# One-hots of the unmerged quads of a sparse product: compared in bf16 on VectorE, scaled on ScalarE

**Profile.** How to read it: one execution, slowest core, us unless ns; L and a number is a source line. 1 busy time by engine, 2 the same in 40 slices (tenths; PEclk the granted TensorE clock), 3 DMA queues, 4 the chain that set the end, 5 groups by cost and what they waited for, 6 DMA issues and landing times.

```text
span 4284.7 us, 86928 instructions
## 1 busy us (share of the span) xinstructions
PE 3093.9 (72%) x20226; PEld 2625.3 (61%) x20227; DVE 3335.8 (78%) x10596; ACT 1535.6 (36%) x4545; POOL 2718.9 (63%) x2771
## 2 busy tenths in 40 slices
PE   6969968995996799656456666656556554698888
PEld 4948857884886688655455555555555553354544
DVE  7979989998999899877777777877667666465665
ACT  6948926861883589000000000000000004454543
POOL 0066656656566566677677777777777775776640
PEclk9989989998998899998788888888888887888999
DMA  0011111111111111232432212222122123599993
GB/s 10 0 45 42 41 38 47 41 39 44 40 43 40 41 43 40 64 102 62 117 86 52 53 52 52 53 53 53 52 53 53 52 61 85 52 120 121 133 136 143
DMA packets 150574, 263.10 MB, mean 61 GB/s; under 512 B 48655, under 2 KB 101182, under 8 KB 145182
## 3 DMA queue, kind: packets, MB, share of 16 engines
q0 software_dynamic: 88000, 180.40, 22.9%
q1 hardware_dynamic: 7074, 51.86, 2.9%
q10 hardware_dynamic: 55228, 27.70, 2.3%
HBM read 195.73 MB, written 64.05 MB: 61 GB/s over the span
## 4 chain that ended last, share of the span: by engine, by line
POOL 27%; DVE 25%; issue 19%; PE 16%; DVEq 6%; DMA 6%; POOLq 0%; ACT 0%; ACTq 0%; SPq 0%
POOL arena L558 23%; DVE arena L828 8%; PE ps_app L1164 5%; DVE arena L796 4%; POOL arena L574 4%; DVE arena L751 3%; PE ps_val L1125 3%; DVEq L802 3%; DMA scores<-arena 2%; DMA arena<-combined_rows,idx 2%; DVE arena L758 2%; PE ps_app L1210 2%; PE ps_idx L1122 2%; DVEq L796 1%; DVEq L828 1%
## 5 line engine op out<-in xcount | busy, mean ns | idle before, releaser
L1164 PE MATMUL ps_app<-arena 128*128 x11520 | 1646.7, 304 | 813.9 <-DVE arena L828 408.3
L1164 PEld LDWEIGHTS ps_app<-arena 128*128 128x128 f32 x11520 | 1534.5, 215 | 935.2 <-issue 932.6
L558 POOL DMA_INDIRECT arena<-in_emb,arena x1175 | 1190.0, 1013 | 856.5 <-issue 344.0
L828 DVE TENSOR_TENSOR arena<-arena,ps_app 128x256 f32 x2880 | 1187.4, 412 | 341.2 <-PE ps_app L1164 291.7
L796 DVE TENSOR_SCALAR arena<-iota_r,arena 128x256 f32<-128x256 f32 x2880 | 1196.5, 417 | 234.2 <-issue 213.5
L558 POOL DMA_INDIRECT arena<-h_rows,arena x1175 | 1132.1, 964 | 376.5 <-issue 372.9
L1312 ACT ACTIVATE arena<-arena 125x128 bf16<-125x128 bf16 x3360 | 1065.5, 570 | 200.7 <-DVE arena L749 200.7
L1367 ACT ACTIVATE arena<-arena 128x128 f32 x70 | 20.6, 295 | 1869.1 <-ACTq L1360 1867.7
L1125 PE MATMUL ps_val<-arena 125*128 125x288 bf16 x3600 | 640.9, 287 | 0.0
L1122 PE MATMUL ps_idx<-arena 125*128 125x288 bf16 x2400 | 496.1, 288 | 42.9 <-ACT arena L1312 42.3
L574 POOL DMA_INDIRECT arena<-combined_rows,idx x400 | 387.5, 969 | 182.9 <-issue 116.7
(11 more groups left out here) (224 smaller groups left out, 2003.5 us busy)
## 6 DMA issues: line engine op xcount, KB each, us to landing
scores<-arena SPq DMA_DIRECT2D x32, 1280.0 KB, 18.0
arena<-in_emb,arena POOLq DMA_INDIRECT x1175
arena<-h_rows,arena POOLq DMA_INDIRECT x1175
scores<-arena SPq DMA_DIRECT2D x8, 1130.5 KB, 21.8
arena<-combined_rows,idx POOLq DMA_INDIRECT x400, 14.6
h_rows<-arena ACTq DMA_DIRECT2D x7, 896.0 KB, 4.8
combined_rows<-arena ACTq DMA_DIRECT2D x7, 896.0 KB
arena<-in_emb ACTq DMA_DIRECT2D x6, 896.0 KB
```

What stands on the lines that cost most here:

```text
L558: pool.indirect_dma_start(out=gath[:, at:at + D], out_offset=None, in_=table[:, :], in_offset=bass.IndirectOffsetOnAxis(ap=idx_s[:, TG0[k] ...
L828: ins = dve.tensor_tensor(part, part, ps_app[n][:, u, :], ALU.add)
L1164: ins = pe.matmul(ps_app[b][:, u, r * P:r * P + P], hot[:, b, u, r * P:r * P + P], gath[:, bass.ds(offs[u], D)], start=True, stop=True)
```

**Old kernel.**

| what | us |
|---|---|
| time, median of 3 runs (4292.88 to 4308.22) | 4302.93 |
| profiled execution, its own time | 4286.47 |
| profiled execution, its span | 4284.7 |
| VectorE busy | 3335.8 (78%) |
| TensorE busy | 3093.9 (72%) |
| GpSimd busy | 2718.9 (63%) |
| ScalarE busy | 1535.6 (36%) |

**Computes.**

```python
h = emb                      # [12501, 128] f32
acc = emb
for _ in range(2):
    h = jax.ops.segment_sum(adj_val[:, None] * h[adj_col], adj_row, num_segments=12501)
    acc = acc + h
graph = acc / 3
combined = graph[items] + item_features[items]      # then attention over 50 places per session
scores = (12 * l2norm(sess_emb)) @ l2norm(graph).T  # [1024, 12501]
```

**Patch.** In quads 48 to 71 of chunks 0 to 3 (every quad up to 57, the odd ones from 58 on, and all 24 in chunk 3) VectorE compares an iota with the row numbers of four tiles in one bf16 instruction, and ScalarE multiplies the result by the edge values, tile by tile, into the f32 one-hot. Ranking's base picks on ScalarE, one loop before, are now issued between these scalings, eight ahead of their use. Ranking's and the permutation's buffers are laid over each other in another order, which makes room for the new buffers.

```diff
+LEAD = 8
+LATE = 48
...
+        row_b = view(TILE0[K - 1] // 2, [TILE0[K - 1]], BF16)
+        hit = view(2 * R * W // 2, [2, R, W], BF16)
...
+        iota_rw = sb("iota_rw", [P, R, W], BF16)
...
+        def by_scalar(k, q):
+            if not isinstance(q, int) or k >= K - 1 or q < LATE:
+                return False
+            return q % 2 == 1 or k + 2 >= K or q < QUADS[k] - SPREAD
...
+            pool.iota(iota_rw[:], [[1, R], [0, W]], base=0, channel_multiplier=0, **kw).then_inc(s_const, 1)
...
+                if k < K - 1:
+                    dve.tensor_copy(row_b[:, at], word)
                 link(dve.tensor_copy(row_s[:, at], word))
...
+            def make_hits(k, q, t, n):
+                rows_of = row_b[:, bass.ds(t, W)].unsqueeze(1).to_broadcast([P, R, W])
+                wait(dve, s_scaled_hit, scaled_after(k, q - 2))
+                dve.tensor_tensor(hit[:, n], iota_rw[:], rows_of, ALU.is_equal).then_inc(s_hit, 1)
...
+                scaled = ahead and by_scalar(k, i + (h + 2))
+                if scaled:
+                    make_hits(k, i + h + 2, t + 2 * W, n)
                 dve.wait_ge(s_mm, mm_base[k] + i + h + 1)
                 for u in range(W):
...
-                    if ahead:
+                    if ahead and not scaled:
                         last = make_hot(t + 2 * W + u, n, u)
-                if ahead:
+                if ahead and not scaled:
                     last.then_inc(s_hot, 1)
...
-                pe.wait_ge(s_hot, mm_base[ph] + at + i + h + 1)
+                if by_scalar(ph, i + h):
+                    pe.wait_ge(s_scaled_hit, scaled_after(ph, i + h))
+                else:
+                    pe.wait_ge(s_hot, hot_after(ph, at + i + h))
...
+            def scale_hits(k, q):
+                n, t = q % 2, TILE0[k] + q * W
+                act.wait_ge(s_hit, scaled_after(k, q))
+                act.wait_ge(s_mm, mm_base[k] + q - 1)
+                for u in range(W):
+                    ins = act.activation(hot[:, n, u, :], hit[:, n, :, u], ACT.Copy, scale=val_s[:, t + u:t + u + 1])
+                ins.then_inc(s_scaled_hit, 1)
...
-            for k in range(K):
-                rank(k)
-                loop(act, CHUNKS[k] // PTURN, lambda i: [perm_turn(k, i, h) for h in range(PR)])
-
+            for k in range(2):
+                rank_first(k)
+                for n in range(NBP):
+                    pick_ahead(k, n)
                 loop(act, CHUNKS[k] // PTURN, lambda i: [perm_turn(k, i, h) for h in range(PR)])
+            for k in range(K - 1):
+                if k:
+                    loop(act, CHUNKS[k + 1] // PTURN, lambda i: [perm_turn(k + 1, i, h) for h in range(PR)])
+                first = QUADS[k] - SPREAD
+                for q in range(LATE - 2, QUADS[k]):
+                    if k + 2 < K and q >= first:
+                        if q == first:
+                            rank_first(k + 2)
+                        for g in range(NBP * (q - first) // SPREAD, NBP * (q - first + 1) // SPREAD):
+                            pick_ahead(k + 2, g)
+                    if q + 2 < QUADS[k] and by_scalar(k, q + 2):
+                        scale_hits(k, q + 2)
```

More of the change, by code:

```diff
@@ L111, in sem @@
             return ctx.enter_context(nc.semaphore(name))
-        WORDS = 45624
+        WORDS = 46352
         arena = sb("arena", [P, WORDS], F32)
@@ L149, in build @@
         byte = view(CMAX, [CMAX], I32)
+        pick_at = top[0]
+        oht = view(PR * PW * CAPMAX // 2, [PR, PW, CAPMAX], BF16)
+        ohi = view(PR * PW * 2 * P // 2, [PR, 2 * P, PW], F16)
+        picked = view(PB * CMAX, [PB, CMAX], F32, at=pick_at)
+        picked_b = view(PB * CMAX, [PB, 2 * CMAX], BF16, at=pick_at)
+        assert pick_at + PB * CMAX <= top[0]
         cnt_at = top[0]
+        ohv = view(PR * PW * 3 * P // 2, [PR, 3 * P, PW], BF16)
+        ohq = view(PR * PW * P // 2, [PR, P, PW], BF16)
         seen = view(2 * GP * CMAX, [2, GP * CMAX], F32, at=cnt_at)
         ohw = view(CMAX * GP // 2, [GP * CMAX], BF16, at=cnt_at + 2 * GP * CMAX)
[L154 to L161, removed]
+        assert cnt_at + 2 * GP * CMAX + GP * CMAX // 2 <= top[0]
         slot_f = view(CAPMAX, [CAPMAX], F32, at=cnt_at)
@@ L167, in build @@
         assert 4 * CAPMAX + 2 * CMAX <= 2 * GP * CMAX
-        top[0] = max(top[0], pick_at + PB * CMAX)
         kept_at, kept = low + ACCW, (2 * ST + 2) * L
@@ L289, in build @@
         s_hot = sem("rows_onehot")
+        s_hit, s_scaled_hit = sem("visits_onehot"), sem("visits_scaled")
         s_mm = sem("tile_products")
@@ L446, in merged, with scaled_after, hot_after @@
                 rank_rest(k + 2)
-        CONSTS, CLEARED, ADDED = 11, 4, 9
+        CONSTS, CLEARED, ADDED = 12, 4, 9
         def final(q):
             return TG[K - 1] + NB // PIECES * (q + 1) if q < PIECES - 1 else CAPS[K - 1]
+        def by_scalar(k, q):
+            if not isinstance(q, int) or k >= K - 1 or q < LATE:
+                return False
+            return q % 2 == 1 or k + 2 >= K or q < QUADS[k] - SPREAD
+        scaled_base = [sum(by_scalar(k, q) for k in range(n) for q in range(QUADS[k])) for n in range(K)]
+        hot_base = [mm_base[n] - scaled_base[min(n, K - 1)] for n in range(K + 2)]
+        def scaled_after(k, q):
+            return scaled_base[k] + sum(by_scalar(k, p) for p in range(q + 1))
+        def hot_after(k, q):
+            return hot_base[k] + (q + 1 - sum(by_scalar(k, p) for p in range(q + 1)) if isinstance(q, int) else q + 1)
         def entries(eng, words, most):
@@ L807, in start_apply @@
                     load_bins((first + n * W) // 2, n)
-                wait(dve, s_hot, mm_base[k])
+                wait(dve, s_hot, hot_base[k])
                 for n in range(2):
@@ L903, in _ @@
             dve.wait_ge(s_sel, 1 + ST * L)
-            dve.wait_ge(s_hot, mm_base[K + 1])
+            dve.wait_ge(s_hot, hot_base[K + 1])
             dve.wait_ge(s_acc, ADDED + mm_base[K + 1] * W)
@@ L1288, in _, with rank_first @@
         def _(act):
-            def rank(k):
-                c, e = CHUNKS[k], slice(0, EP)
-                oh2 = oh[e, 0:GB * c].rearrange("p (b c) -> p b c", c=c)
+            def rank_first(k):
                 act.wait_ge(s_base, k + 1)
@@ L1294, in rank, with pick_base, pick_ahead @@
                     load_edges(act, k + 1)
[L1296 to L1301, removed]
+                for n in range(LEAD):
+                    pick_base(k, n)
+            def pick_base(k, n):
+                c, e, g = CHUNKS[k], slice(0, EP), n % GB
+                oh2 = oh[e, 0:GB * c].rearrange("p (b c) -> p b c", c=c)
+                act.wait_ge(s_pickf, k * NBP + n + 1)
+                act.activation(picked[e, g, 0:c], oh2[:, g, :], ACT.Copy, scale=base_w[e, n:n + 1]).then_inc(s_based, 1)
+            def pick_ahead(k, n):
+                if n + LEAD < NBP:
+                    pick_base(k, n + LEAD)
+            def scale_hits(k, q):
[5 more added lines that the diff above has]
+                ins.then_inc(s_scaled_hit, 1)
             def perm_turn(k, i, h):
```

**Outcome.** Change in run time: +0.43%.

The changed kernel takes 4316.6 us (median of 7 runs, 4311.05 to 4325.9), the kernel before beside it 4298.48 us (7 runs): a ratio of 1.0043, 95% interval 1.0029 to 1.0057. It is slower by 18 us. The profiled execution took 4316.6 us, with a span of 4314.8 us.

A forecast was written before the change was run, and what follows sets the result against it. VectorE was taken to set the pace in the 75 quads, GpSimd in the fifth chunk. Some 7 us gained, not all arriving, against 2 to 3 us cost, gave about 4 below 4302.93: 4299 us, 8 in 10 between 4272 and 4325.

The forecast's parts named there:

- a small gain in the 75 quads: Quads behind the merged part of chunks 0 to 3: 0.1 us less each, some 7 us over all 75.
- That additions in a row cost their latency: VectorE's additions in scaled quads stand one behind another and start 0.6 us apart, 0.18 us idle per succession.
- the saving of 1 us per quad: VectorE in scaled quads: four one-hots of 0.41 to 0.43 us replaced by one comparison estimated at 0.65 us.
- A scaled quad at 2.75 us: VectorE's time per scaled quad: about 0.6 + 3 x 0.6 + 0.35 = 2.75 us, 0.1 us less than before.
- Alternating quads counted like the others: All 75 quads, 17, 17, 17 and 24 in the first four chunks, were priced at 0.1 us less each.
- Nothing lost in the fifth chunk's gathers: GpSimd sets the fifth chunk's stretch, waiting for TensorE only 17.1 of 300 us; no delay to its gathers was priced.
- ScalarE has the time for it: ScalarE in scaled quads: four 256-element products take about 1.8 us, less than the additions; ranking picks still fit.
- The rival: ScalarE's strided reads take 0.56 us each, scaling becomes the wait: 0.4 us more per quad, 30 us, 4333 us; slower: 0.25.
- 2 to 3 us for a larger iota and copies: A larger iota at the start and four copies of row numbers together cost 2 to 3 us.

**Why the prediction was wrong.**

The forecast was no measurable change, 4299 us, from a small gain in the 75 quads that got the comparison and the scaling. Measured were 4316.6 us against 4298.48, a ratio of 1.0043 (1.0029 to 1.0057).

**The main cause.** The bf16 comparison took the place of four one-hots that had cost little, because they ran in the latency of the four additions: 2.88 us a quad with them, 2.69 for the additions alone. Without them VectorE's additions wait for each other, and the comparison stands on top: 2.90 us a quad, so nearly nothing is gained. Where scaled and unscaled quads alternate (quads 58 to 71 of chunks 0 to 2), 2 us are lost per chunk. And the comparison holds up GpSimd's gathers, which set the pace of the fifth chunk, by 5 us. With no quad scaled and all else of the change kept, the ratio was 0.9998; with the scaling kept and the comparison left out, 0.9978. In the trace the alternating quads and the gathers make about 11 of the 17.5 us by which the second layer began later; the rest is not explained.

**That additions in a row cost their latency: right.** Forecast was 0.6 us from start to start, measured 0.59 and 0.60. So the saving of 1 us per quad that the instruction count promises was rightly refused.

**A scaled quad at 2.75 us: mis-sized.** It took 2.90. The sum had 0.6 for the comparison, three spacings of 0.6 and 0.35 for the last addition; the spacing after the second addition, where the registers of a later quad are read, is 0.77. The sum had left that reading out, although it stands in the kernel before too, as 0.54 us between two starts in place of some 0.33 (VectorE's timeline of before, from 562.27 to 562.81):

```profile
561.95 0.41 DVE L796 TENSOR_SCALAR arena<-iota_r,arena 128x256 f32<-128x256 f32 x1
562.27 0.41 DVE L828 TENSOR_TENSOR arena<-arena,ps_app 128x256 f32 x1
562.81 0.41 DVE L796 TENSOR_SCALAR arena<-iota_r,arena 128x256 f32<-128x256 f32 x1
563.14 0.41 DVE L828 TENSOR_TENSOR arena<-arena,ps_app 128x256 f32 x1
```

The forecast 0.1 us less per quad became 0.02 us more. Nor does the forecast add up as stated: 0.1 us in the 51 quads outside the fourth chunk, less 2 to 3 us, is 2 to 3 us less than before, not 4.

**Alternating quads counted like the others: the step that failed first.** All 75 quads got one price. From quad 58 on of chunks 0 to 2 only every second quad is scaled; with these 21 scaled alone, a pair took 6.1 us in place of 5.76, 6.0 us were lost over three chunks, and the kernel took 1.0036 (1.0024 to 1.0048) of the time before. In a row of scaled quads each comparison at least covers the latency of the addition before it; at the change to an unscaled quad two additions meet, and 0.37 us more pass (0.70 us from one to the next, not 0.33).

**Nothing lost in the fifth chunk's gathers: the step that failed second.** The prediction saw that GpSimd sets that stretch and that a gain there would not arrive. It put the new instruction's effect on GpSimd at nothing, without a reason. The trace of before had a sign of it, a gather that began together with the permutation's 512-element comparison (L749, the row by which the new one was priced) and took 1.25 us in place of 0.94:

```profile
1710.98 1.25 POOL L558 DMA_INDIRECT arena<-in_emb,arena  x1 [0.30 <-issue]
1710.98 0.42 DVE L749 TENSOR_TENSOR arena<-iota_q,arena 125x512 bf16<-125x512 bf16 x1
```

With only the fourth chunk's quads scaled, gathers that began within a comparison took up to 1.36 us for 0.94, and the kernel took 1.0019 (1.0008 to 1.0031) of the time before. Over 48 gathers beside those quads the mean was 1068 ns in the changed kernel, and 964 ns in the same stretch with no quad scaled: 48 x 0.104 = 5.0 us.

**ScalarE has the time for it: right.** Four scalings were forecast at 1.8 us and took 1.79. The rival was that ScalarE's reads with a stride take 0.56 us each, so that TensorE waits for the scaling. They took 0.52, and TensorE waited for VectorE, in the changed kernel as with the comparison left out.

**2 to 3 us for a larger iota and copies: not seen in the time.** The iota took 2.24 us at the start, but with all fixed parts kept the time was that of the kernel before to within 0.1%.

**What stays open.** With the 21 alternating quads alone the kernel lost 0.36%, with the fourth chunk's alone 0.19%; together 0.55%, against 0.43% for the whole change, which agrees within the intervals. Of the 15 us that the alternating quads cost alone only 6.0 are seen in those quads. Of the 17.5 us by which the second layer's first gather came later in the changed kernel, alternating quads and gathers account for about 11; 3 us stood there before the first addition and about 3 in the merged parts, which the change does not touch. No run told those apart. The two traces differ by 30 us in all, more than the 18 us of the medians: some 13 of them pass in the scores at the end (from GpSimd's first gather of the sessions, at 3608.24 us, to the end 706.6 us, against 693.3 before and 691 to 696 in the four experiments), where the kernels do the same.

**What to carry to other kernels.**

Before an instruction is moved off the engine that sets the pace, look at what ran in its shadow: a chain of instructions that wait for each other, with independent ones in between, gets hardly shorter when the independent ones leave. Price the chain alone first (here 2.69 us against 2.88), and think of putting what replaces them between its links rather than ahead of it (no run here tried that). And ask of every new instruction which engine beside it is the limit of some stretch: here a comparison with two inputs in SBUF delayed GpSimd's gathers, and where GpSimd sets the pace, that delay was paid in full.

**What the runs showed of the hardware that I had not expected.**

- GpSimd's gathers are held up by VectorE's 0.68 us comparison of two SBUF operands until some 0.56 us behind its start: begun 0.08 us into it they take 1.42 us, begun 0.16 us into it 1.34, begun 0.41 us into it 1.09, begun 0.55 us into it 0.95. Of 31 gathers that began 0.2 us or more before a comparison 26 took 0.94 or 0.95 us and none more than 1.18; one that began 0.10 us before it took 1.61. The exception is a comparison that began 0.02 us ahead of a gather: it took 0.74 us, the longest of 75 in the changed kernel as well (678 to 744 ns), and that gather 0.94.
- The hold-up locks the two engines' rhythms together: in the changed kernel two gathers took 1.35 + 0.30 + 0.94 + 0.30 = 2.9 us, the period of a quad, so that every second one met a comparison for several quads in a row, 0.14 to 0.16 us behind its start.
- Gathers hold up VectorE's f32 one-hots too: in the kernel before, one-hots that began 0.42 to 0.44 us into a gather of 0.94 us took 0.62 to 0.64 us, those that began 0.35 to 0.39 us into one 0.40 to 0.42. A quad in which such a one-hot stood behind the reading of the registers took 3.09 us and not 2.88, while most scaled quads in a row took 2.90 or 2.91.
- VectorE starts an instruction 0.33 us after the one before where additions and one-hots alternate and nothing is waited for, although one lasts 0.41 us; behind an addition that it waits for, 0.59 us. The Trainium skill, page "VectorE: DVE Perf Modes", section "The DRAIN you can't avoid", states that a semaphore after each instruction costs nothing extra in a row of copies. Here an addition that waits for the one ahead starts 0.26 us later than an instruction that waits for nothing; no run here has additions in a row without that wait, so for additions the page's comparison was not made.
